# Turning the rounded exponentials on TensorE instead of by DMA in the second attention

### Which function is being tuned?

```python
def _L1_xattn_ref(x, cond, Wq, bq, Wkv, bkv, Wp, bp):
    ...
    q = (x @ Wq + bq).reshape(1, B * N, H, hd)
    kv = (cond @ Wkv + bkv).reshape(1, -1, 2, H, hd)
    k, v = (kv[:, :, 0], kv[:, :, 1])
    ...
    q = _fq_sym(q, axis=-1)
    k = _fq_sym(k, axis=-1)
    v = _fq_sym(v, axis=2)
    attn = jnp.einsum('bhqd,bhkd->bhqk', q, k)
    attn = jax.nn.softmax(attn.astype(jnp.float32), axis=-1)
    attn = _fq_unsigned(attn, axis=-1)
    out = jnp.einsum('bhqk,bhkd->bhqd', attn, v)
    out = jnp.transpose(out, (0, 2, 1, 3)).reshape(B, N, C)
    return out @ Wp + bp
```

### What was edited?

Each piece's blocks are turned by TensorE (`turn_e`) into one of two PSUM tiles that go round among all uses (`USES`, `tile`, `take`); ScalarE copies the turned blocks to SBUF, two bf16 values as one float32 column (`copy_columns`), and each head's values to a gathering tile O (`copy_values`). The values product comes two rounds after the scores instead of three. The DMA transposes go. The maximum over partitions for the values' step moves into the stage before; GpSimd no longer scales values, ScalarE rounds 12 of the 23 blocks of values through int16.

```diff
         PER = CLOAD // 128
@@ -837,6 +838,8 @@
             pool.drain()
             nc.gpsimd.affine_select(out=identb[:], in_=identb[:], compare_op=ALU.not_equal, fill=1.0, base=0,
                                     pattern=[[-1, 128]], channel_multiplier=1).then_inc(ident_ready, 1)
+            pool.wait_ge(vmax_ready, 1)
+            nc.gpsimd.partition_all_reduce(vall[:], vmax[:], 128, bass.bass_isa.ReduceOp.max).then_inc(vall_ready, 1)
...
                 dve.drain()
+            dve.sem_inc(vmax_ready, 1)
+            dve.wait_ge(vall_ready, 1)
...
 
-    CUT = 16
+    CUTS = ((0, 8), (8, 16), (16, NK))
...
     NU = H1 * LAST + PACK
-    LAG, NIT = 3, 3
+    LAG, NIT, NX = 3, 2, 2
...
         IT = part(NIT * NK * 64).bitcast(BF16).rearrange("p (b c q) -> p b c q", b=NIT, c=NK)
+        O = part(2 * D).rearrange("p (b n) -> p b n", b=2)
...
-        pV, pX = ps("pV", [128, 512]), ps("pX", [128, 512])
-
-        pack_in, vall_ready, vstep_ready, v_scaled = sem("pack_in"), sem("vall_s"), sem("vstep_s"), sem("v_scaled")
+        pX = [ps(f"pX{i}", [128, 512]) for i in range(NX)]
...
         USES = [(n, 0) for n in ("x", "q0", "q1", "q2", "vT", "q3a", "q3b")]
-        USES += [extra(u) for u in range(NU + LAG) if extra(u)] + [(n, LAST) for n in ("o", "y0", "y1", "y2")]
+        for u in range(NU + LAG):
+            if 0 <= u - 1 < NU:
+                USES.append(("t0", u - 1))
+            if 0 <= u - 2 < NU:
+                USES.append(("v", u - 2))
+            if 0 <= u - 1 < NU:
+                USES += [("t1", u - 1), ("t2", u - 1)]
+            if extra(u):
+                USES.append(extra(u))
+        USES += [(n, LAST) for n in ("o", "y0", "y1", "y2")]
         PLACE = {use: n for n, use in enumerate(USES)}
+
+        def tile(use):
+            return pX[PLACE[use] % NX]
+
+        def full(engine, use):
+            engine.wait_ge(x_full, PLACE[use] + 1)
+
+        def freed(use):
+            return x_free[PLACE[use] % NX]
+
+        def copied(engine, use):
+            engine.wait_ge(freed(use), PLACE[use] // NX + 1)
+
+
+        def columns(u, s):
+            a, b = CUTS[s]
+            return IT[:, u % NIT, a:b, :].rearrange("p r t -> p (r t)").bitcast(F32), tile((f"t{s}", u))[:, 0:64 * (b - a)]
+
+
+        def heads_of(u):
+            t, i, packed = spot(u)
+            n = 128 if packed else D1
+            return O[:, t % 2, i * n:(i + 1) * n], tile(("v", u))[:, 0:n]
...
-        AIDED = PAIRS[7:]
+        AIDED = PAIRS[0:6]
 
         @block.sync
         def _(sp):
             sp.wait_ge(zero_ready, 1)
             for k in range(NE + OVER):
                 sp.dma_start(env["xslot"][128 * k:128 * (k + 1), :], zero[:]).then_inc(env["slots_zero"], 16)
...
-            for u in range(NU):
-                b = u % NIT
-                if u >= NIT:
-                    sp.wait_ge(v_full, u - NIT + 1)
-                sp.wait_ge(rounded, PARTS * u + 2)
-                sp.dma_start_transpose(IT[:, b, 0:CUT, :], I[:, u % 2, 0:128 * CUT]).then_inc(it_in[b], 16)
-                sp.wait_ge(rounded, PARTS * u + 3)
...
+            sp.wait_ge(qnew_ready, NT)
+            for j in range(PACK):
+                sp.dma_start(qpack[R6 * j:R6 * (j + 1), :], qstep[0:R6, LAST % 2, PACK * j:PACK * (j + 1)]).then_inc(pack_in, 16)
...
             def take(use):
-                if PLACE[use]:
-                    pe.wait_ge(x_free, PLACE[use])
+                if PLACE[use] >= NX:
+                    pe.wait_ge(freed(use), PLACE[use] // NX)
...
+            def turn_e(u, s):
+                take((f"t{s}", u))
+                pe.wait_ge(rounded, PARTS * u + s + 1)
+                out = tile((f"t{s}", u))[:].bitcast(BF16)
+                a, b = CUTS[s]
+                for ch in range(a, b):
+                    mm = nc.tensor.transpose(out[:, 128 * (ch - a):128 * (ch - a + 1)], I[:, u % 2, 128 * ch:128 * (ch + 1)],
+                                             identb[:])
+                mm.then_inc(x_full, 1)
+
             def values(u):
                 t, i, packed = spot(u)
-                pe.wait_ge(it_in[u % NIT], 32 * (u // NIT + 1))
-                if i == 0 and t:
-                    pe.wait_ge(O_ready, t)
+                take(("v", u))
+                for s in range(PARTS):
+                    copied(pe, (f"t{s}", u))
+                bank = tile(("v", u))
                 for ch in range(NK):
                     n = KROWS[ch]
                     if packed:
-                        out = pV[:, 128 * i:128 * (i + 1)].rearrange("q (j d) -> q j d", d=D1)
+                        out = bank[:, 0:128].rearrange("q (j d) -> q j d", d=D1)
                         rhs = V[0:n, ch, :].rearrange("k (j p d) -> k j p d", j=PACK, p=PACK)[:, :, i, :]
                     else:
-                        out, rhs = pV[:, i * D1:(i + 1) * D1], V[0:n, ch, i * D1:(i + 1) * D1]
+                        out, rhs = bank[:, 0:D1], V[0:n, ch, i * D1:(i + 1) * D1]
                     mm = nc.tensor.matmul(out, IT[0:n, u % NIT, ch, :], rhs, start=(ch == 0), stop=(ch == NK - 1))
-                mm.then_inc(v_full, 1)
...
-                    if s == 0:
-                        if u >= LAG:
-                            values(u - LAG)
-                    else:
-                        extra_work(extra(u), s - 1)
+                    if s == 0 and u:
+                        extra_work(extra(u - 1), 1)
+                    if s == 1 and 0 <= u - 2 < NU:
+                        values(u - 2)
+                    if 0 <= u - 1 < NU:
+                        turn_e(u - 1, s)
+                extra_work(extra(u), 0)
+            extra_work(extra(NU + LAG - 1), 1)
...
-            def scale_values(a):
-                v = Vf[:, a:a + 2, :]
-                nc.gpsimd.tensor_tensor(v, v, vinv[:].unsqueeze(1).to_broadcast([128, 2, D]), ALU.mult).then_inc(v_scaled, 1)
-
-            pool.wait_ge(vstep_ready, 1)
-            for a in AIDED[0:2]:
-                scale_values(a)
             add_bias_q(0)
-            scale_values(AIDED[2])
             scale_q(0)
-            scale_values(AIDED[3])
...
-                        pool.wait_ge(it_in[(u - 2) % NIT], 32 * ((u - 2) // NIT + 1))
+                        full(pool, ("t2", u - 2))
...
+            def copy_columns(u, s):
+                full(act, (f"t{s}", u))
+                if s == 0 and u >= NIT:
+                    full(act, ("v", u - NIT))
+                to, out = columns(u, s)
+                nc.scalar.copy(to, out).then_inc(freed((f"t{s}", u)), 1)
+
+            def copy_values(u):
+                t, i, packed = spot(u)
+                full(act, ("v", u))
+                if i == 0 and t >= 2:
+                    act.wait_ge(O_ready, t - 1)
+                to, out = heads_of(u)
+                nc.scalar.copy(to, out).then_inc(freed(("v", u)), 1)
...
-            for name in ("x", "q0", "q1", "q2", "vT", "q3a", "q3b"):
+            for name in ("x", "q0", "q1", "q2", "vT"):
+                copy_extra((name, 0))
+            for n, a in enumerate(AIDED):
+
+                v = V[:, a:a + 2, :].bitcast(I16)
+                act.wait_ge(v_scaled, n + 1)
+                nc.scalar.copy(v, Vf[:, a:a + 2, :])
+                act.drain()
+                nc.scalar.copy(V[:, a:a + 2, :], v)
+            for name in ("q3a", "q3b"):
                 copy_extra((name, 0))
             for u in range(NU + LAG):
                 for s in range(PARTS):
@@ -1345,6 +1401,10 @@
                         exps(u, s)
                     if s == 0 and u:
                         copy_extra(extra(u - 1))
+                    if s == 1 and 0 <= u - 2 < NU:
+                        copy_values(u - 2)
+                    if 0 <= u - 1 < NU:
+                        copy_columns(u - 1, s)
             copy_extra(("o", LAST))
...
-                dve.wait_ge(v_full, H1 * t + n)
+                copied(dve, ("v", H1 * t + n - 1))
                 if t < LAST:
-                    per_head = lambda t_: t_[:].rearrange("p (h d) -> p h d", d=D1)
-                    nc.vector.tensor_tensor(per_head(On), per_head(pV), rden[:].to_broadcast([128, H1, D1]), ALU.mult)\
+                    per_head = lambda t_: t_.rearrange("p (h d) -> p h d", d=D1)
+                    nc.vector.tensor_tensor(per_head(On), O[:, t % 2, :].rearrange("p (h d) -> p h d", d=D1), rden[:].to_broadcast([128, H1, D1]), ALU.mult)\
                         .then_inc(O_ready, 1)
...
-                    nc.vector.tensor_tensor(v, v, vinv[:].unsqueeze(1).to_broadcast([128, 2, D]), ALU.mult)
+                    mm = nc.vector.tensor_tensor(v, v, vinv[:].unsqueeze(1).to_broadcast([128, 2, D]), ALU.mult)
+                    if a in AIDED:
+                        mm.then_inc(v_scaled, 1)
+                        continue
                     dve.drain()
                     nc.vector.tensor_scalar(V[:, a:a + 2, :], v, MAGIC, -MAGIC, ALU.add, ALU.add)
 
-            own = PAIRS[0:7]
```

(75 more changed lines are left out.)

### What does the profiler show before the change?

One profiled execution on the slowest core, in us unless ns is written; L12 is line 12 of the kernel. 1 busy time (PEld: TensorE's weight loads), 2 busy tenths in 40 slices (PEclk: granted clock), 3 DMA queues, 4 the chain that ended last, 5 costly groups with the idle time before them and its releaser, 6 DMA issues. The chain is left out here.

```text
span 1863.4 us, 26124 instructions
## 1 busy us (share of the span) xinstructions
PE 1623.6 (87%) x9011; PEld 909.9 (49%) x9011; DVE 1093.8 (59%) x2111; ACT 851.3 (46%) x1542; POOL 379.2 (20%) x399
## 2 busy tenths in 40 slices
PE   4899999999999998588999648888888898789993
PEld 1555555555555554375555413444344343547772
DVE  4564646455554644444777688888888888231112
ACT  1433343434343434341444337877878777202210
POOL 0000000000000000000000046666666666120103
PEclk9899999999999999799999868999899888799997
DMA  9100000000000000500210149889899888688974
GB/s 302 41 1 20 0 20 0 20 0 20 0 20 3 17 5 0 192 29 23 91 34 26 46 141 162 159 156 163 147 163 163 151 154 149 170 262 288 340 241 128
DMA packets 350957, 188.74 MB, mean 101 GB/s; under 512 B 306242, under 2 KB 312302, under 8 KB 350862
## 3 DMA queue, kind: packets, MB, share of 16 engines
q1 hardware_dynamic: 346574, 173.60, 38.7%
q0 software_dynamic: 4288, 13.90, 2.1%
HBM read 90.86 MB, written 21.23 MB: 60 GB/s over the span
## 5 line engine op out<-in xcount | busy, mean ns | idle before, releaser
L1143 PE MATMUL d_pS<-K3T,d_Q3T 96*128 96x512 bf16 (+1 forms) x1152 | 330.0, 402 | 59.1 <-DVE d_mx L1386 40.3
L1336 ACT ACTIVATE Vf<-d_pS,d_nm,d_qstep 128x1024 int16<-128x1024 f32 (+1 forms) x288 | 331.6, 1152 | 92.6 <-PE d_pS L1143 78.6
L1386 DVE TENSOR_REDUCE d_mx<-d_pS 128x1 f32<-128x1024 f32 (+1 forms) x300 | 343.4, 1156 | 50.6 <-PE d_pS L1143 46.2
L1283 POOL CAST Vf<-Vf 128x1024 bf16<-128x1024 int16 (+1 forms) x300 | 295.2, 992 | 172.3 <-ACT Vf L1336 144.9
L351 ACT ACTIVATE a_P<-a_pS,a_nm,a_qscale 100x461 f32<-100x461 f32 x128 | 94.2, 737 | 228.9 <-DVE a_nm L458 228.8
L1143 PEld LDWEIGHTS d_pS<-K3T,d_Q3T 96*128 96x128 bf16 x1152 | 87.6, 102 | 226.0 <-DVE d_mx L1386 131.6
L836 POOL MEMSET identb<- 128x128 bf16 x1 | 0.2, 204 | 862.5 <-POOLq L546 862.5
L456 DVE TENSOR_REDUCE a_mx<-a_pS 100x1 f32<-100x461 f32 x128 | 81.2, 634 | 102.6 <-PE a_pS L255 99.2
L223 PE MATMUL a_pR<-a_wq,a_xnT 128*100 128x512 f32 x256 | 120.9, 617 | 7.1 <-DVE a_qr L409 6.3
L254 PE MATMUL a_pS<-a_kT,a_qT 128*100 128x461 f32 x256 | 120.8, 553 | 4.6 <-ACT a_kT L347 2.6
L283 PE MATMUL a_pY<-a_wo,a_aT 128*100 128x512 f32 x256 | 115.8, 595 | 5.3 <-DVE a_aT L477 5.3
(11 more groups left out here) (304 smaller groups left out, 2459.6 us busy)
## 6 DMA issues: line engine op xcount, KB each, us to landing
e_w<-in_w SPq DMA_DIRECT2D x28, 704.0 KB, 7.2
e_w<-in_w SPq DMA_DIRECT2D x28, 512.0 KB, 8.0
xslot<-d_zero SPq DMA_DIRECT2D x28, 256.0 KB, 3.1
e_got<-xslot SPq DMA_DIRECT2D x28, 256.0 KB, 5.1
yslot<-e_y POOLq DMA_DIRECT2D x28, 256.0 KB, 6.8
a_kr<-in_ctxT SPq DMA_DIRECT2D x8, 722.0 KB, 4.1
scratch<-in_ctxF SPq DMA_DIRECT2D x11, 512.0 KB, 3.8
e_w<-in_w SPq DMA_DIRECT2D x28, 192.0 KB, 9.3
```

Source lines behind the costliest of these rows:

```text
L1143: mm = nc.tensor.matmul(out[:, a:a + n], Q3T[:, i, :], K3T[:, i, key + a:key + a + n], start=True, stop=True)
L1283: nc.gpsimd.tensor_copy(I[:, u % 2, key:key + keys], E[:, u % 2, key:key + keys]).then_inc(rounded, 1)
L1336: nc.scalar.activation(E[:, u % 2, key:key + keys], pE[s][:, 0:keys], ACT.Exp, bias=nm[:, u % 2:u % 2 + 1], scale=qpack[:, i:i + 1] if pac ...
L1386: nc.vector.tensor_reduce(mx[:, first + s:first + s + 1], pM[s][:, 0:PIECE[s][1]], AX, ALU.max)\
```

### How long did it take before?

| | |
|---|---|
| time, median of 3 (lowest to highest) | 1861.94 us (1859.92 to 1864.19) |
| profiled execution: time, span | 1865.13 us, 1863.4 us |
| granted TensorE clock, mean of the span | 0.936 |
| busy share of the span: PE, DVE, ACT, POOL | 87%, 59%, 46%, 20% |
| DMA queue q1, share of 16 engines' span | 38.7% |
| loop of the second attention | about 1100 to 1600 us of the span |

### What was predicted before the run?

ScalarE and TensorE, both nearly full in one ring with VectorE, were to bound the loop at 6.1 us a round: +125 us, less about 7 before the loop and 4 at its end, summed as +114; 1973 us, likely 1925 to 2010.

### What happened to the run time?

Slower: a run takes 2.2% more time than it did.

| | before | after |
|---|---|---|
| time, median (lowest to highest) | 1861.89 us (1859.92 to 1864.19) | 1903.83 us (1901.82 to 1904.68) |
| ratio, 95% interval | | 1.0223 (1.0206 to 1.0241) |
| span of the profiled execution | 1863.4 us | 1902.9 us |
| first exponential starts | 1104.1 us | 1090.6 us |
| first exponential to end of the last one | 484.6 us | 540.5 us |

The four lower rows are read from the two timelines. They split the 39.5 us between the spans: the loop +55.9, the start -13.5, the pipeline's end -1.6, the last stage -1.3.

What follows compares the result with a forecast made beforehand.

Steps and rivals of the forecast that it cites:

- the DMA's turning costs the loop little: Loop: DMA waits show only on GpSimd, 18.6 us in all, so taking the turning off the DMA frees little.
- ScalarE goes above 4.85 us by itself: Loop round: ScalarE's about 3.85 us plus the added copies exceed 4.85 us even with no idle left.
- the copies at 1.85 us a round: ScalarE in the loop: two copies of 512 columns, one of 448, one of 32, at 0.82 ns a column.
- ScalarE at 5.7 us in all (perhaps 5.5): Loop round: about 3.85 us held now plus 1.85 us of copies; 5.5 us where neighbours overlap.
- TensorE's turns bring TensorE to 5.8 us too: Loop round: 23 turns add 1.5 to 1.75 us to 4.2 us busy, about 5.8 us.
- two nearly full engines in one ring make 6.1: Loop: ScalarE and TensorE, sharing a ring with VectorE, give 6.1 us a round, +1.25 us x 100 = +125 us.
- The allowance for the ring: Loop round: 6.1 us expected where TensorE comes to about 5.8, two nearly full engines sharing one ring with VectorE.
- about 11 us come back outside the loop: Outside the loop: about 7 us given back before it and about 4 us at the pipeline's end.
- 7 ahead of it: Before the loop: 4 us from VectorE multiplications slowed beside GpSimd's, and roundings taken by ScalarE; about 7 us together.
- 4 at the pipeline's end: Pipeline's end: one round shorter, about 4 us given back.
- The forecast's terms, 125 less 11: Whole kernel: +125 us in the loop less about 7 and 4 us, summed as +114 us; 1973 us named.
- Its rival: Loop: copies slip wholly into ScalarE's 83 us idle, DMA waits go; round 4.85, about 1852 us; chance given only as little.

### Why the direction was right and the size wrong

The kernel became 2.2% slower, 1861.89 to 1903.83 us (+42), where 1973 us (1925 to 2010, +111) had been forecast. The main cause is ScalarE: in each of the 100 rounds it now copies the turned pieces and the values between its exponentials, and its time sets the round, 5.43 us instead of 4.85. With TensorE's turns cut from 23 a round to 3 and the copies left as long, the kernel took 1903.51 us, so the turns cost nothing beside the copies; with the copies cut to 64 columns and all turns left, 1884.96 us; with both cut, 1849.23 us.

1. The forecast held that the DMA's turning costs the loop little, so that taking it away frees little: right, as far as the runs show it. With copies and turns nearly gone and no DMA turning, the loop took 487.3 us; in the kernel before it took 484.6, and 477.9 in a run of it that had only the part ahead of the loop changed. The few copies and turns that stayed could hide a small gain. In the trace of the kernel before, GpSimd stood 18.6 us of 420 behind the DMA, and TensorE's values product 2.0 us in the whole span.

2. It held that ScalarE goes above 4.85 us by itself, so that the kernel must get slower: right, and it is what happened. ScalarE's waits ahead of the exponentials fell from 83.1 us in 420 to 13.9 in 400; it is busy 0.94 to 0.96 of the time.

3. It took the copies at 1.85 us a round and ScalarE at 5.7 us in all (perhaps 5.5): mis-sized. ScalarE's busy time a round rose from 0.790 x 4.85 = 3.83 us to 0.943 x 5.43 = 5.12, that is by 1.29 us (over 1150 to 1550 us from 3.89 to 5.19, by 1.30), though the four copies' own durations add up to 2 x 0.616 + 0.577 + 0.206 = 2.0. Durations of neighbours overlap. The timeline of the kernel after shows how (start, duration, instruction):
```profile
1303.38 1.20 ACT L1383 ACTIVATE Vf<-d_pS,d_nm,d_qstep 128x1024 int16<-128x1024 f32 x1 [0.17 <-PE d_pS L1170]
...
1304.48 0.19 ACT L1383 ACTIVATION_READ_ACCUMULATOR Vf<-d_pS,d_nm,d_qstep 128x1 f32 x1
1304.58 0.17 ACT L1370 COPY Vf<-d_pX 128x32 f32<-128x32 f32 x1
1304.64 0.59 ACT L1362 COPY Vf<-d_pX 128x512 f32<-128x512 f32 x1
...
1305.12 1.07 ACT L1383 ACTIVATE Vf<-d_pS,d_nm,d_qstep 128x840 int16<-128x840 f32 x1
```
   From start to start the copy of 32 columns takes 0.06 us and not 0.17, that of 512 columns 0.48 and not 0.59: each instruction starts about 0.1 us before the one ahead of it ends. The Trainium skill, page "ScalarE: Activation LUTs", section "What ACT_TABLE_LOAD costs", says that back-to-back ACTIVATEs overlap by about 93 ns; these lines agree (0.09 to 0.11 us). The forecast's 1.85 us less 93 ns for each of the four copies would be 1.48 us, an estimate by that page; the busy share gives 1.29.

4. It held that TensorE's turns bring TensorE to 5.8 us too, and that two nearly full engines in one ring make 6.1: this step failed. TensorE's turns do not set the round: with 20 of the 23 left out TensorE was 0.83 busy, and the round stayed at 5.43 us. With all turns and short copies the round was 5.26 us, so TensorE alone holds it at no more than that. Its term was mis-sized in the same way as ScalarE's (kernel after):
```profile
1301.80 0.61 PE L1207 MATMUL d_pX<-identb,Vf 128*128 128x128 bf16 x8
...
1302.25 1.03 PE L1170 MATMUL d_pS<-K3T,d_Q3T 96*128 96x512 bf16 x4
```
   Eight turns last 0.61 us, but the scores behind them start after 0.45 (and after 0.44 behind the other 8 and the 7); counted so, the 23 turns of a round take 1.33 us (58 ns each), where 1.5 to 1.75 had been forecast. Twenty turns, about 1.15 us, lengthened a round with short copies by only 0.36 us (4.90 to 5.26). Its busy time is not work that only adds up: it reads 0.87 both in the kernel before and with 3 turns and short copies, in rounds of 4.85 and 4.90 us; in the kernel before part of it was at a lower granted clock (0.86 to 0.98 in stretches of 100 us, 1.00 in the kernel after). The allowance for the ring, 0.3 us over the fuller engine, came out (5.43 - 5.12 = 0.3; 0.24 over 1150 to 1550 us), but by luck: two nearly full engines were its reason, and it was as large (0.23 us over the same stretch) where TensorE was 0.83 busy.

   Steps 3 and 4 make the miss together. With TensorE's 5.26 alone put right, ScalarE's 5.7 and the allowance would still give 6.0 us; with ScalarE's 5.12 alone, TensorE's 5.8 would still give 6.1. With both, 5.12 + 0.3 is the round that was measured, and 100 rounds cost 55.9 us instead of 125.

5. It held that about 11 us come back outside the loop, 7 ahead of it and 4 at the pipeline's end: the traces have 16.4, of it 13.5 ahead of the first exponential, 1.6 at the pipeline's end and 1.3 later, for which no run gives a cause. Ahead of the loop it put the moved maximum over partitions at nothing. VectorE's first step towards the values' scale, before and after (start, duration, instruction, wait):
```profile
1064.52 0.73 DVE L748 TENSOR_SCALAR vstep<-d_vall 128x512 f32<-128x512 f32 x1 [6.99 <-POOL d_vall L1238]
1058.56 0.40 DVE L748 TENSOR_SCALAR vstep<-vall 128x512 f32<-128x512 f32 x1
```
   VectorE waited 6.99 us for that maximum in the kernel before; it now starts 6.0 us earlier, and the other 7.5 of the 13.5 us are close to the 7 that were forecast for the multiplications and roundings. Put alone on the kernel before, the part ahead of the loop gave 0.37% (0.12 to 0.62), 2 to 11.5 us, so it is not a gain that comes through in full everywhere. (The forecast's terms, 125 less 11, add up to 1976 us and not to the 1973 that it names; that is small beside the miss.)

6. Its rival, not slower if the copies slip into ScalarE's idle time: about two thirds of that idle time was indeed used up (from 0.21 to 0.06 of the time), but it was smaller than the copies, so the rest lengthened the round.

### What carries over to other kernels?

Work that is taken off a DMA path for which nothing waits long, and put on engines in a tight ring, costs what the fullest of them has no idle time left for, not the sum over all: ask which engine is full afterwards, and cut the work of each alone to see it. Size added instructions from start to start in a dense stretch of the timeline, since durations overlap: by about 0.1 us between ScalarE's instructions here, and eight turns on TensorE took 0.45 us and not 0.61. Do not add new work to TensorE's busy share as if that were all work. A change in two parts should be priced in two parts: here the traces have 13.5 us given back ahead of the loop, and four times as much lost in it.

### What did the runs show of the hardware?

The time of the kernel before varies with TensorE's granted clock. Its 19 executions beside the experiments go from 1847.67 us at a mean clock of 0.948 to 1870.71 us at 0.928; ten executions with the part ahead of the loop changed go the same way, from 1839.7 us at 0.948 to 1856.7 at 0.932. The kernel after stays within 3 us, at 0.959 to 0.961, with 1.00 granted all through its loop. A stretch of the kernel before (us; busy time and instructions of PE, PEld, DVE, ACT, POOL; granted clock, DMA share, GB/s):
```profile
1475.00:1500.00 25.00, 22.13 (x166) 9.11 (x166) 18.65 (x26) 18.98 (x31) 15.73 (x16) 0.71 0.79 150
1500.00:1525.00 25.00, 23.93 (x231) 12.13 (x228) 19.86 (x29) 19.85 (x35) 15.70 (x17) 0.95 0.82 152
```
A granted clock of 0.71 is a stretch spent partly at the lower of its two levels, 1.2 instead of 2.4 GHz. TensorE stands there behind VectorE's maxima again and again (its weight loads of the scores wait 14.7 us for them between 1450 and 1500 us). Whether the waits bring the dips or the dips lengthen the waits was not tried. Where ScalarE sets the round, a clock of 0.95 to 0.98 showed no cost: the kernel with 3 turns a round ran at it and took as long as the kernel after at 1.00, though with 20 turns less to do.
